# B of a selective scan split into bfloat16 parts over 128 partitions, and seven more products on GpSimd

## What was changed

- W_xproj's B and C columns stand once and not three times in `w_x`, so `dbc` has 38 rows and not 102. B of a sequence (16 x 1024) is read back from memory as 128 partitions x 128 steps, split there into three parts (two ScalarE copies, two GpSimd subtractions, each 128 x 128), stored to memory and loaded as 48 rows into `st`. These steps are 1 to 5 units behind the projection; the transfers are issued by ScalarE.
- Units 0, 1 and 2 are spread by TensorE from the float32 B rows of `dbc`, with no parts needed. The convolution of tile 1 moves from ahead of unit 0 into units 0 to 2, and the jobs that follow it move by up to three units.
- GpSimd makes the product with B for 54 units and not 47.

```diff
-ROWS = 3 * 2 * N_ST + RANK
+ROWS = 2 * N_ST + RANK
+B_ROWS, B_BLOCKS, B_COLS = 3 * N_ST, 8, L // 8
 LOADS = [4, 7, 12, 8]
 
...
+EARLY_UNITS = 3
+
+FIRST = [("cen", 0), ("var", 0), ("cen", 1), ("var", 1), ("conv", 0), ("conv", 2), ("xp", 0, 0), ("dt", 0)]
 
 PLAN = [
-    (1, "xp", 1, 0, 0), (3, "xp", 1, 0, 1), (6, "dt", 1, 0), (6, "dt", 1, 1), (8, "conv", 3, 0), (11, "conv", 3, 1),
-    (15, "conv", 5, 0), (18, "conv", 5, 1), (23, "dt", 2, 0), (23, "dt", 2, 1), (25, "xp", 0, 1, 0),
-    (27, "xp", 0, 1, 1), (28, "conv", 4, 0), (31, "conv", 4, 1), (36, "dt", 3, 0), (36, "dt", 3, 1),
+    (0, "conv", 1, 0), (1, "conv", 1, 1), (4, "xp", 1, 0, 0), (6, "xp", 1, 0, 1), (9, "dt", 1, 0), (9, "dt", 1, 1),
+    (11, "conv", 3, 0), (14, "conv", 3, 1), (17, "conv", 5, 0), (20, "conv", 5, 1), (24, "dt", 2, 0),
+    (24, "dt", 2, 1), (26, "xp", 0, 1, 0), (28, "xp", 0, 1, 1), (29, "conv", 4, 0), (32, "conv", 4, 1),
+    (36, "dt", 3, 0), (36, "dt", 3, 1),
     (38, "xp", 1, 1, 0), (40, "xp", 1, 1, 1), (43, "z", 0, 0), (44, "z", 0, 1), (46, "cen", 2, 0), (47, "cen", 2, 1),
     (49, "var", 2, 0), (50, "var", 2, 1), (52, "dt", 4, 0), (52, "dt", 4, 1), (54, "cen", 3, 0), (55, "cen", 3, 1),
     (57, "var", 3, 0), (58, "var", 3, 1), (60, "conv", 6, 0), (63, "conv", 6, 1), (68, "dt", 5, 0), (68, "dt", 5, 1),
...
+
+def steps_of(name, *job):
+
+    if name == "conv" and job[0] == 1:
+        return 1 if job[1] == 0 else 2
+    return STEPS.get(name, 1)
+
+
+DONE_AT = {p[1:]: p[0] + steps_of(*p[1:]) for p in PLAN}
 CONVS = [j[1] for j in JOBS if j[0] == "conv" and j[2] == 0]
 SEQS = [j[1:3] for j in JOBS if j[0] == "xp" and j[3] == 0]
-POOL_UNITS = (4, 7, 14, 17, 20, 23, 28, 33, 38, 45, 50, 57, 63, 66, 68, 73, 76, 79, 82, 84, 93, 97, 99, 102, 108, 111,
-              115, 118, 121, 126, 129, 132, 137, 144, 148, 157, 160, 162, 165, 170, 173, 176, 179, 182, 185, 187, 189)
+POOL_UNITS = (4, 6, 8, 14, 17, 20, 23, 26, 31, 35, 38, 44, 48, 51, 58, 62, 65, 67, 73, 76, 79, 82, 84, 88, 93, 96, 98,
+              101, 104, 109, 111, 114, 117, 121, 126, 129, 132, 135, 141, 144, 147, 150, 156, 160, 162, 165, 170, 173,
+              176, 178, 181, 184, 187, 189)
 B_RING, B_AHEAD, B_LOAD = 2, 4, 4
-MID_LAG, LOWEST_LAG = 5, 6
+SPLIT_LAGS = (1, 2, 3, 4, 5)
 
 
...
         xn = sb("xn", [C, B, PAD + L + PAD])
         var = sb("var", [C, L])
...
         dbc = sb("dbc", [ROWS, 4, L])
-        st = sb("st", [ROWS - RANK, 4, L], BF16)
-        mid = sb("mid", [2 * N_ST, L], BF16)
+        st = sb("st", [B_ROWS, 4, L], BF16)
+        b_left = sb("b_left", [128, B_COLS])
+        b_parts = sb("b_parts", [128, 3, B_COLS], BF16)
...
@@ -394,8 +410,10 @@
             def front(k):
 
                 for at, name, *job in PLAN:
-                    if name == "conv" and at <= k < at + TAPS:
-                        conv_job(*job, k - at)
+                    if name == "conv" and at <= k < at + steps_of(name, *job):
+                        taps = TAPS // steps_of(name, *job)
+                        for j in range(taps * (k - at), taps * (k - at) + taps):
+                            conv_job(*job, j)
                     if name == "xp" and at <= k < at + 2:
                         xp_job(*job, k - at)
                     if name == "dt" and at == k:
...
@@ -414,16 +432,24 @@
                 if k >= UNITS or k in POOL_UNITS:
                     return
                 tile, n = divmod(k, N_ST)
-                if k == first_product(tile):
+                if k == 0:
+                    left(pe, J("xp", 0, 0, 1))
+                if k == max(first_product(tile), EARLY_UNITS):
                     for s in tile_seqs(tile):
-                        pe.wait_ge(st_done, SEQS.index(s) + 1)
+                        pe.wait_ge(st_done, 16 * (SEQS.index(s) + 1))
                 if k >= 2:
                     pe.wait_ge(scanned, k - 1)
+                if k < EARLY_UNITS:
+                    for th in range(2):
+                        mm = pe.matmul(bu[:, k % 2, cols(th)], pick_f[0:N_ST, n:n + 1].to_broadcast([N_ST, 128]),
+                                       dbc[0:N_ST, 0, cols(th)], start=True, stop=True)
+                    mm.then_inc(spread, 1)
+                    return
                 for th in range(2):
                     for b, d in tile_seqs(tile):
                         rows = tile_rows(tile, b)
                         mm = pe.matmul(bu[rows, k % 2, cols(th)],
-                                       pick[:, n:n + 1].to_broadcast([ROWS - RANK, rows.stop - rows.start]),
+                                       pick[:, n:n + 1].to_broadcast([B_ROWS, rows.stop - rows.start]),
                                        st[:, seq_slot(b, d), cols(th)], start=True, stop=True)
                 mm.then_inc(spread, 1)
 
...
@@ -476,14 +502,13 @@
                     xp_job(0, 0, th, part)
             for th in range(2):
                 dt_job(0, th)
-            for th in range(2):
-                for j in range(TAPS):
-                    conv_job(1, th, j)
+            for k in range(2):
+                spread_b(k)
             pe.wait_ge(set_up, 4)
-            spread_b(0)
             pe.wait_ge(loaded[3], 16 * LOADS[3])
             for k in range(UNITS):
-                spread_b(k + 1)
+                if k:
+                    spread_b(k + 1)
                 front(k)
                 if k >= SUM_LAG:
                     sum_states(k - SUM_LAG)
...
@@ -542,23 +567,44 @@
                 slot = seq_slot(b, d)
                 if b >= 2 and th == 0:
                     act.wait_ge(c_stored[slot], 16)
-                    act.wait_ge(st_done, SEQS.index((b - 2, d)) + 1)
                     act.wait_ge(job_done, J("dt", tile_of("H", 0, d), 1))
                 leave(("xp", b, d, th), dbc[:, slot, cols(th)], bank("xp", b, d, th)[0:ROWS, :], ACT.Copy)
                 if th == 1:
                     left(act, J("xp", b, d, 1))
                     act.dma_start(bc_d[2 * b + d], dbc[0:2 * N_ST, slot, :]).then_inc(c_stored[slot], 16)
-                    if b >= 2:
-                        act.wait_ge(spread, products_before(N_ST * (tile_of("H", 0, d) + 1)))
-                    nc.scalar.activation(st[:, slot, :], dbc[0:ROWS - RANK, slot, :], ACT.Copy).then_inc(st_high, 1)
+
+            def fetch_b(b, d):
+
+                slot, i = seq_slot(b, d), SEQS.index((b, d))
+                act.wait_ge(c_stored[slot], 16 * (b // 2 + 1))
+                if i:
+                    act.wait_ge(b_low, i)
+                rows = bc_d[2 * b + d, 0:N_ST, :].rearrange("n (k c) -> (n k) c", c=B_COLS)
+                act.dma_start(b_left[:, :], rows).then_inc(b_back, 16)
+
+            def high(b, d):
+                i = SEQS.index((b, d))
+                act.wait_ge(b_back, 16 * (i + 1))
+                if i:
+                    act.wait_ge(parts_stored, 16 * i)
+                nc.scalar.activation(b_parts[:, 0, :], b_left[:, :], ACT.Copy).then_inc(b_high, 1)
 
             def middle(b, d):
+                act.wait_ge(b_rest, SEQS.index((b, d)) + 1)
+                nc.scalar.activation(b_parts[:, 1, :], b_left[:, :], ACT.Copy).then_inc(b_mid, 1)
+
+            def store_parts(b, d):
+                i = SEQS.index((b, d))
+                act.wait_ge(b_low, i + 1)
+                act.dma_start(st_d[i].rearrange("q n (k c) -> (n k) q c", c=B_COLS), b_parts[:, :, :])\
+                    .then_inc(parts_stored, 16)
+
+            def load_parts(b, d):
                 slot, i = seq_slot(b, d), SEQS.index((b, d))
-                act.wait_ge(st_rest, i + 1)
-                if i:
-                    act.wait_ge(st_done, i)
-                nc.scalar.activation(st[64:96, slot, :], dbc[64:96, slot, :], ACT.Copy).then_inc(st_mid, 1)
-                nc.scalar.activation(mid[0:32, :], dbc[0:32, slot, :], ACT.Copy).then_inc(st_mid, 1)
+                act.wait_ge(parts_stored, 16 * (i + 1))
+                if b >= 2:
+                    act.wait_ge(spread, products_before(N_ST * (tile_of("H", 0, d) + 1)))
+                act.dma_start(st[:, slot, :], st_d[i].rearrange("q n t -> (q n) t")).then_inc(st_done, 16)
 
             def dt_left(tile, th):
                 kind = kind_of(tile)
...
@@ -586,8 +632,10 @@
                             silu(job[0])
                     if done == k and name == "xp":
                         xp_left(*job)
-                    if done + MID_LAG == k and name == "xp" and job[2] == 1:
-                        middle(*job[0:2])
+                    if name == "xp" and job[2] == 1:
+                        for lag, step in zip(SPLIT_LAGS, (fetch_b, high, middle, store_parts, load_parts)):
+                            if done + lag == k:
+                                step(*job[0:2])
                     if done == k and name == "dt":
                         dt_left(*job)
                     if done == k and name == "cen":
...
@@ -657,13 +705,15 @@
                 xp_left(0, 0, th)
             for th in range(2):
```

(86 more changed lines are left out.)

## What the kernel has to compute

```python
xz = x @ W_in                         # x: 8 sequences (4 images, 2 directions) of L = 1024 steps, 96 channels
xr, z = split(xz, 2)                  # 192 channels each
xr = silu(causal_conv4(xr) + conv_b)
dbl = xr @ W_xproj                    # 6 columns for dt, 16 for B, 16 for C
dt = softplus(dbl[..., :6] @ W_dt + b_dt)
Bm, Cm = dbl[..., 6:22], dbl[..., 22:]
h = exp(dt_t[:, :, None] * A) * h + (dt_t * x_t)[:, :, None] * B_t[:, None, :]   # 16 states per channel
y_t = einsum('ben,bn->be', h, C_t)
out = ((y + xr * D) * silu(z)) @ W_out
```

## Where the time went without the edit

| stretch, us | TensorE | VectorE | ScalarE | GpSimd | clock |
| --- | --- | --- | --- | --- | --- |
| 25 to 50 | 23.35 | 3.57 | 17.45 | 1.82 | 0.93 |
| 50 to 700 (13 stretches added) | 608.63 | 613.51 | 424.37 | 609.88 | 0.87 to 1.00 |
| 800 to 1095 | 265.75 | 244.51 | 53.13 | 255.26 | 0.94 |

### Profiler output for the unedited kernel

One profiled execution on the slowest core, in us unless ns is written; L12 is line 12 of the kernel. 1 busy time (PEld: TensorE's weight loads), 2 busy tenths in 40 slices (PEclk: granted clock), 3 DMA queues, 4 the chain that ended last, 5 costly groups with the idle time before them and its releaser, 6 DMA issues. The chain is left out here.

```text
span 1094.4 us, 9566 instructions
## 1 busy us (share of the span) xinstructions
PE 1010.2 (92%) x3234; PEld 365.6 (33%) x3234; DVE 895.0 (82%) x588; ACT 531.4 (49%) x557; POOL 889.4 (81%) x362
## 2 busy tenths in 40 slices
PE   7899999999999998999996979899999999999568
PEld 2233333333333332333332323323333333333122
DVE  1299999989999998999999999800587798989982
ACT  5766757876775774667666646120303013011212
POOL 0089999989998999899989999500498989999990
PEclk9989999989999998999999999979999999999679
DMA  3345667646676665765556875276786897956102
GB/s 92 120 161 177 224 190 181 188 162 207 213 195 179 193 233 171 192 195 182 190 201 182 202 229 209 70 184 96 159 131 119 148 161 134 170 91 83 37 0 82
DMA packets 115872, 173.25 MB, mean 158 GB/s; under 512 B 64506, under 2 KB 77536, under 8 KB 115824
## 3 DMA queue, kind: packets, MB, share of 16 engines
q1 hardware_dynamic: 112368, 165.66, 58.4%
q10 hardware_dynamic: 3456, 6.99, 2.2%
HBM read 147.91 MB, written 11.23 MB: 145 GB/s over the span
## 5 line engine op out<-in xcount | busy, mean ns | idle before, releaser
L723 POOL TENSOR_TENSOR hc<-h,c_rep 128x1024 f32<-128x1024 f32 x191 | 446.7, 2358 | 34.3 <-DVE h L776 31.0
L776 DVE TENSOR_TENSOR_SCAN h<-a,bu 128x1024 f32<-128x1024 f32 x192 | 434.6, 2281 | 14.7 <-issue 0.9
L455 PE MATMUL y_ps<-hc,ident 128*128 128x512 f32 x768 | 372.7, 610 | 10.1 <-POOL hc L723 9.3
L611 ACT ACTIVATE a<-dt,a_neg 128x1024 f32<-128x1024 f32 x192 | 217.8, 1145 | 120.1 <-DVE h L776 119.6
L455 PEld LDWEIGHTS y_ps<-hc,ident 128*128 128x128 f32 x768 | 141.8, 191 | 207.9 <-issue 175.3
L1265 POOL TENSOR_TENSOR prod_p<-vw,at 128x3584 f32<-128x3584 f32 x18 | 130.4, 7244 | 82.4 <-ACT at L1220 81.1
L763 DVE TENSOR_TENSOR bu<-bu,u 128x1024 f32<-128x1024 f32 x145 | 175.6, 1211 | 17.4 <-PE bu L425 17.3
L733 POOL TENSOR_TENSOR b_rep<-b_rep,u 128x1024 f32<-128x1024 f32 x47 | 110.8, 2357 | 48.4 <-DMA b_rep<-bc_d 48.4
L1120 PE MATMUL sc_ps<-x,w_up 128*64 128x480 f32 (+3 forms) x672 | 142.2, 574 | 0.0
L1120 PE MATMUL sc_ps<-x,w_low 96*64 96x480 f32 (+6 forms) x672 | 136.5, 556 | 0.0
L1208 ACT ACTIVATE sc<-sc_ps,rel 128x512 f32<-128x512 f32 x24 | 16.5, 688 | 223.6 <-PE sc_ps L1120 223.6
(11 more groups left out here) (130 smaller groups left out, 823.2 us busy)
## 6 DMA issues: line engine op xcount, KB each, us to landing
c_rep<-bc_d SPq DMA_DIRECT2D x128, 512.0 KB, 4.0
c_rep<-bc_d SPq DMA_DIRECT2D x128, 256.0 KB, 4.1
b_rep<-bc_d SPq DMA_DIRECT2D x32, 512.0 KB, 5.3
vw<-v_d SPq DMA_DIRECT2D x24, 532.0 KB, 8.5
x<-qk SPq DMA_DIRECT2D x66, 140.0 KB, 4.5
b_rep<-bc_d SPq DMA_DIRECT2D x30, 256.0 KB, 5.1
scores_d<-sc ACTq DMA_DIRECT2D x48, 98.0 KB
at<-scores_d SPq DMA_DIRECT2D x48, 98.0 KB, 4.7
```

The lines of the kernel that those rows point to most:

```text
L455: mm = pe.matmul(y_ps[:, cols(th)], ident[:, :], hc[:, k % HC_RING, cols(th)], start=(n == 0 and d == 0), stop=(n == N_ST - 1))
L611: nc.scalar.activation(a[:, k % A_RING, :], dt[:, tile % 2, :], ACT.Exp, scale=a_neg[:, kind_of(tile), n:n + 1]).then_inc(exp_done, 1)
L723: nc.gpsimd.tensor_tensor(hc[:, k % HC_RING, :], h[:, k % H_RING, :], c_rep[:, k % C_RING, :], ALU.mult).then_inc(hc_done, 1)
L776: nc.vector.tensor_tensor_scan(scan_order(h[:, k % H_RING, :], d), scan_order(a[:, k % A_RING, :], d), scan_order(bu[:, k % 2, :], d), 0.0 ...
```

## On the chip

New time over old: 1.0094, so slower.

The changed kernel takes 1105.9 us, the median of six runs (1100.89 to 1108.82), beside 1096.07 us for the kernel before: ratio 1.0094, 95% interval 1.0075 to 1.0113. It is slower by about 10 us. The profiled execution took 1108.82 us with a span of 1106.9 us, 12.5 us over that of before.

What follows compares the result with a forecast made beforehand. TensorE, VectorE and GpSimd, all nearly full, were taken to bound the scan stage together, with savings only where VectorE and GpSimd both lose work. 1095.6 - 7 (steady part) - 5 (start) = 1083.6 us; predicted 1083.5 us, range 1078 to 1091 us.

Steps and rivals of the forecast that it cites:

- TensorE loses seven spreads and gains three in float32, about even: TensorE's work in the stage from 50 to 700 us: seven spreads lost, three float32 ones gained, about no change.
- No one of them bounds the stage alone, and time is saved only as far as VectorE and GpSimd both lose work: From 50 to 700 us TensorE, VectorE and GpSimd are each busy 609 to 614 of 650 us, sharing the limit.
- The work taken from VectorE and GpSimd: Steady part, 50 to 700 us: VectorE loses 8.5 us, GpSimd about 7 us net, so 6 to 8 us saved.
- The earlier start: Before the scans: first scan at about 45 to 46 us, 6 to 7 us earlier, of which 5 us counted.
- the parts' way through memory: At unit 3, which needs the parts after two round trips through memory: takes back about 1 us of the start.
- sixteen short subtractions: On GpSimd: replacement subtractions of 128 columns, estimated at 0.4 us each, some 6 us for sixteen.
- the waits of ScalarE's in-order queue for transfers: Rival: ScalarE's transfer waits delay decays and copies 2 to 3 us per sequence, about 1099 us; slower was given 0.04.
- the forecast sum: Whole kernel: 1095.6 us less 7 us in the steady part and 5 us at the start, 1083.6 us.

## Review

### Why the prediction was wrong

The main cause of the loss is the height of the spread matmuls. The change cut the rows that TensorE contracts when it spreads B from 96 to 48, between sums that contract 128. With 48 or 64 rows, going into such a spread and out of it takes TensorE 0.296 us longer than with 96 rows (2.45 against 2.15 us from one spread to the next, at full clock). The changed kernel has 87 such spreads in its 128-row tiles. All 87 pay 0.103 us of it on the way in and within; the rest is paid where sums or another job of at least 96 rows and over 64 columns follow, which holds for 36 (20 before sums, 16 before a convolution) to 52 of them. That is an estimated 16 to 19 us more for TensorE. With nothing changed but the spreads padded to 96 rows, the kernel took 1096.2 us (ratio to before 1.0016) and not 1105.9 us (1.0094). The converse holds too: the kernel before, with its spreads cut from 96 to 64 rows (which leaves out the middle part of B) and nothing else, went from 1094.15 to 1100.09 us (ratio 1.0059).

The Trainium skill bears on this in TensorEngine Tiling (Array Packing), Tiling Modes: the array can be divided into tiles of 64 rows, and "Changing tiling mode (not just tile) drains the TensorE". If a matmul of 48 rows runs in such a mode, a 48-row spread between 128-row sums would by that rule pay twice, on the way in and on the way out, and a 96-row one of 128 columns never. The starts agree: 0.525 against 0.429 us in, 0.306 against 0.215 us out, and once more 0.533 against 0.432 us to the second sum. No run here shows the mode itself.

Step by step:

- "TensorE loses seven spreads and gains three in float32, about even" is the step that failed. It counted matmuls and columns and not rows. The number of matmuls in the stage is indeed even (1601 and 1603), but TensorE's busy time there rose from 602.60 to 637.71 us.
- "No one of them bounds the stage alone, and time is saved only as far as VectorE and GpSimd both lose work" left out TensorE, though it was as full by the table, and is the second part of the same miss. In the kernel before, the 48 matmuls that add D times x to y left out, some 20 us of TensorE, made the kernel 10 us faster (1084.11 us), with VectorE and GpSimd unchanged. So more work for TensorE can cost time there.
- The work taken from VectorE and GpSimd was sized right: VectorE lost 8 us of products, the subtractions fell to 0.42 us each (I had 0.4), 6.0 us in all for 14 in place of 29.8. It didn't turn into time in the changed kernel: from the first scan to the last the stage grew from 640.3 to 662.6 us. Neither the seven products moved to GpSimd nor the order of jobs shows a part in the loss: with the 47 products of before the changed kernel took 1104.48 us, with the order of before 1105.04 us.
- The earlier start was nearly right in its size and wrong in its worth. The first scan came at 46.76 and not 52.04 us, 5.3 us earlier (6 to 7 were predicted). I let it lose about 1 us to the parts' way through memory; by unit 3, which waits for them, 4.3 us were lost, and at unit 16 the whole lead was gone. With 96-row spreads 2.9 us of a lead of 6.3 us were left there.
- The forecast charged the split path only its sixteen short subtractions, some 6 us of GpSimd, and kept the waits of ScalarE's in-order queue for transfers as a rival that would lead to 1099 us. This path isn't what made the kernel slower than before, but it is the second term that was sized wrong. With 96-row spreads and all splits the kernel took 1096.2 us, with those of seven sequences left out 1084.57 us. The 9.7 us of the spreads' height and these 11.6 us make up nearly all of the 22.3 us between the forecast sum, 1083.6 us, and the 1105.9 us measured. That 1084.57 us is so near the sum is in part luck: it lacks 5.9 us of subtractions that the sum had counted, and up to 5 us of it may be a higher clock. What part of the 11.6 us is waiting, and what part the subtractions, 4.2 us of copies and 7.4 us of issuing transfers, stays open. Giving the transfers more units to land cut ScalarE's waits for them from 34.1 to 18.8 us, raised those for GpSimd from 6.9 to 15.0 us and left the time at 1095.71 us.
- Whether TensorE's work hides a part of the gain in the kernel with 96-row spreads stays open too. Without the same 48 matmuls it took 1097.89 us, no less than with them, but at a lower clock: TensorE stood at half for 51.8 us of the stage and not 29.1.

The clock probably made the loss larger. Between the first and the last scan it stood at half for 23.9 us before, 52.3 us in the changed kernel and 29.1 us with the spreads at 96 rows. Half the difference of 23 us, some 12 us, is the most that this can cost TensorE in the profiled executions. Over all runs the mean granted clock was 0.956 in the changed kernel and 0.961 with 96-row spreads, some 12 us more at half clock and worth up to 6 of the 9.7 us between them. The timeline of the changed kernel, 131 to 145 us, shows what TensorE did before one of the falls, at 140.1 us: a 48-row spread, then the projection for dt with 6 rows, and then the sums of two units, which take 5.40 us. It is one example; the trace doesn't say which of these jobs mattered.

```profile
136.53 0.60 PE L451 MATMUL bu<-st,pick 48*128 48x512 bf16 x2
...
137.07 1.93 PE L379 MATMUL f_ps<-dbc,w_dt 6*64 6x512 f32 x8
...
138.93 5.40 PE L481 MATMUL y_ps<-hc,ident 128*128 128x512 f32 x8
```

In the kernel with 96-row spreads the same jobs, from 131 to 138 us, keep the clock, and the eight matmuls take 3.70 us:

```profile
131.74 0.60 PE L452 MATMUL bu<-st,pick 96*128 96x512 bf16 x2
...
132.26 1.93 PE L380 MATMUL f_ps<-dbc,w_dt 6*64 6x512 f32 x8
...
134.12 3.70 PE L482 MATMUL y_ps<-hc,ident 128*128 128x512 f32 x8
```

The Trainium skill has such a case in TensorE: Matmul & The Clock Gate, the section "A second HAM failure mode: psum-queue depth-cycling": short idle times between groups of matmuls let the clock swing between its two levels, and throughput drops. The trace of the changed kernel agrees in the swing, with 13 stretches at the half level against 4, and not in the cause: of its 11 falls behind 60 us, six (at 140.1, 181.0, 355.1, 416.5, 577.0 and 621.3 us) follow 8 us in which the records, whose ends are modelled, show no idle time of TensorE. What lets the clock fall there stays open. The two costs, the longer way in and out and the clock, aren't separated by a run either. In the kernel before with 64-row spreads the half clock grew only by 6.8 us, at most 3.4 of the 6 us lost, so the longer way in and out carries at least the rest there.

### What to carry to other kernels

A matmul that contracts fewer rows isn't cheaper (0.227 us with 48 or 64 rows, 0.220 with 96), and one of 48 or 64 rows between matmuls of 128 costs more than its own columns: look at the starts of neighbouring matmuls, not at their durations or counts, and try padding with rows of zero weight. Where three engines are each 94% busy, price a change on all three, and ask of each whether taking 20 us of its work away alone would shorten the stage. When work is taken away to test that, compare the granted clocks before the times: in one of the two kernels here the clock may have taken back what the test gave. A detour through memory that takes work from busy engines has a price of its own, here 11 to 12 us for seven sequences in waits, copies, subtractions and issuing, and spreading its steps out didn't lower it.

### What the runs showed that I had not expected

- The price of a short spread between sums is the same at 48 and at 64 rows (0.525, 0.227, 0.306, 0.533 us) and nil at 96, so over these three heights it goes in a step and not with the rows. The kernel before paid it already in its 64-column tiles, where into a spread of 96 rows x 64 columns it took 0.522 us and not 0.429.
- TensorE stood at the half clock for longer where it had less to do: without the 48 matmuls for D times x the half clock in the stage rose from 23.9 to 34.1 us in the kernel before, which still became 10 us faster, and from 29.1 to 51.8 us in the changed kernel with 96-row spreads, which became no faster.
- The same kernel varies from run to run, with a granted clock of 0.950 to 0.964 in the changed one: it ran from 1100.89 to 1108.82 us, and with 96-row spreads from 1090.97 to 1100.66 us, so single executions of the two overlap nearly and only the medians and ratios tell them apart.
